# Late tiles by one-hot products, three experts loaded early, and row fetches ahead of deliveries

### What does this kernel compute?

```python
# N = 6250 nodes, 256 features, 206250 edges; 16 experts, top 2, hidden size 512
def reference(x, src, dst, ...):
    x = x + gnn(layernorm(x), edges, W, a_src, a_dst, gamma, beta)   # attention over edges, residual, norm, ELU
    x = x + ffn(layernorm(x), gate_w, gate_b, w1, b1, w2, b2, gamma, beta)
    return x

def ffn(x, gate_w, gate_b, w1, b1, w2, b2, gamma, beta):
    topk_vals, topk_idx = top_k(x @ gate_w + gate_b, 2)
    topk_w = softmax(topk_vals)
    h = relu(einsum('bsh,ehf->bsef', x, w1) + b1)
    expert_out = einsum('bsef,efh->bseh', h, w2) + b2
    sel = take_along_axis(expert_out, topk_idx[..., None], axis=2)
    y = x + sum(topk_w[..., None] * sel)
    return (y - mean(y)) / sqrt(var(y) + 1e-5) * gamma + beta
```

### What does the change do?

In the tail the entries of the last two tiles, 47 and 48 now, both come from one-hot products; only tile 46 is scattered. The constants come from VectorE and not from GpSimd. Three experts instead of two are loaded there, and the weight loads share two semaphores. In the expert stage GpSimd issues, for the first 16 tiles, the fetch before the delivery; VectorE makes the gates of tiles 0 and 1 together in step 1, and adds beta to `x_all` in steps 8 to 14 instead of 1 to 7.

```diff
-WLOADS = ((0, 2), (2, 4), (4, 8), (8, 12), (12, 16))
+DVE_HEAD = 4
+BETA_AT = 8
+WLOADS = ((0, 3), (3, 5), (5, 8), (8, 12), (12, 16))
...
+    def settle(self, dve, link, a, ps_route, place):
         dve.wait_ge(self.ranks_done, a + 1)
...
+        dve.tensor_tensor(place, self.base[:, :], ps_route[:, EXPERTS:2 * EXPERTS], ALU.add)
+        link(dve.tensor_tensor(self.base[:, :], self.base[:, :], ps_route[:, 2 * EXPERTS:3 * EXPERTS], ALU.add))
...
             pool.wait_ge(finish.listed, 16 * EXPERTS * (a - 1))
-            for n in range(2):
-                finish.scatter(pool, a - 1 + n, n)
+            finish.scatter(pool, a - 1)
             pool.wait_ge(steps, 1)
-            pool.wait_ge(finish.put, 64)
+            pool.wait_ge(finish.put, 32)
...
-            for c in range(2):
+            for c in range(4):
                 pe.matmul(ps_ids[:, 0:P], late_lane[:, c, :], late_row[:, c, :], start=(c == 0), stop=False)
...
+            finish.spots_of_listed(dve, link)
             finish.lift(dve, link, b)
-            finish.spots_of_listed(dve, link)
...
+            dve.tensor_tensor(late_row[:, :, :], lane[:, :].unsqueeze(1).to_broadcast([P, 4, P]),
+                              late_at[:, 0, :, :].rearrange("p t c -> p (t c)").unsqueeze(2).to_broadcast([P, 4, P]), ALU.is_equal)
+            link(dve.tensor_tensor(late_lane[:, :, :], lane[:, :].unsqueeze(1).to_broadcast([P, 4, P]),
+                                   late_at[:, 1, :, :].rearrange("p t c -> p (t c)").unsqueeze(2).to_broadcast([P, 4, P]), ALU.is_equal))
+            dve.tensor_tensor(late_lane[:, :, :], late_lane[:, :, :],
+                              finish.ids[:, a:b + 1, :].rearrange("p t c -> p (t c)").unsqueeze(2).to_broadcast([P, 4, P]),
                               ALU.mult).then_inc(steps, 1)
...
-            for i in range(B):
+            for i in range(DVE_HEAD * B):
+                if i + FFN_AHEAD >= B:
+                    fetch((i + FFN_AHEAD) % B, i + FFN_AHEAD, i < B)
                 if i >= FFN_LAG:
                     deliver((i - FFN_LAG) % B, (i - FFN_LAG) % 2, i - FFN_LAG)
-                if i + FFN_AHEAD >= B:
-                    fetch((i + FFN_AHEAD) % B, i + FFN_AHEAD, True)
-            with pool.Fori(1, passes) as it:
+            with pool.Fori(DVE_HEAD, passes) as it:
                 for k in range(B):
                     deliver((k - FFN_LAG) % B, (k - FFN_LAG) % 2, it * B + (k - FFN_LAG))
                     fetch((k + FFN_AHEAD) % B, it * B + k + FFN_AHEAD, False)
...
-                if not (head and i < 1):
-                    b = (k - 1) % B
...
+                if head and i == 1:
+                    weigh(0, 1, 0)
+                    weigh(1, 2, 1)
+                elif not (head and i <= 2):
+                    weigh(o, i, (k - 1) % B)
...
-                if head and 1 <= i <= NGRP:
-                    if i == 1:
+                if head and 0 <= i - BETA_AT < NGRP:
+                    if i == BETA_AT:
                         dve.wait_ge(scale_in, 16)
```

More of the change, by code:

```diff
@@ L136, in build @@
         norms = Norms(sem)
-        w_in = [sem(f"w_in{q}") for q in range(len(WLOADS))]
+        w_in = [sem(f"w_in{q}") for q in range(2)]
         weights, listers, nodes = (ctx.enter_context(ExitStack()) for _ in range(3))
@@ L1504, in __init__ @@
         self.base, self.base_i = sb("base", [P, EXPERTS]), sb("base_i", [P, EXPERTS], I32)
-        self.base_f, self.at_f, self.at_i = sb("base_f", [P, EXPERTS]), sb("at_f", [P, 2]), sb("at_i", [P, 3, 2], I32)
+        self.base_f, self.at_f, self.at_i = sb("base_f", [P, EXPERTS]), sb("at_f", [P, 2]), sb("at_i", [P, 2], I32)
         self.spots_ready, self.put = sem("spots_ready"), sem("put_l")
@@ L1606, in scale_outer, with choose @@
                                  ALU.mult, ALU.mult).then_inc(self.scale2_ready, 1)
-    def choose(self, dve, link, a, ps_route, c=0):
+    def choose(self, dve, link, a, ps_route, c=0, pick=None):
+        pick = self.pick[:, :, :] if pick is None else pick
         dve.wait_ge(self.logits_done, a + 1)
@@ L1616, in choose @@
         link(dve.tensor_copy(self.top_f[:, :], self.top_i[:, 0:2]))
-        link(dve.tensor_tensor(self.pick[:, :, :], self.expert_no[:, :].unsqueeze(1).to_broadcast([P, 2, EXPERTS]),
+        link(dve.tensor_tensor(pick, self.expert_no[:, :].unsqueeze(1).to_broadcast([P, 2, EXPERTS]),
                                self.top_f[:, :].unsqueeze(2).to_broadcast([P, 2, EXPERTS]), ALU.is_equal))
-        link(dve.tensor_tensor(self.both[:, :], self.pick[:, 0, :], self.pick[:, 1, :], ALU.add))
+        link(dve.tensor_tensor(self.both[:, :], pick[:, 0, :], pick[:, 1, :], ALU.add))
         dve.tensor_scalar(self.both_h[:, :], self.both[:, :], self.valid[:, bass.ds(a, 1)], None,
@@ L1648, in spots_of_listed @@
         link(dve.tensor_reduce(self.at_f[:, :], self.hit[:, :, :], AX.X, ALU.add))
-        dve.tensor_tensor(self.at_i[:, 0, :], self.at_f[:, :], self.rank[:, :], ALU.add).then_inc(self.spots_ready, 1)
-    def settle(self, dve, link, a, n, ps_route):
-        link(dve.tensor_tensor(self.base_f[:, :], self.base[:, :], self.expert_row[:, :], ALU.add))
+        dve.tensor_tensor(self.at_i[:, :], self.at_f[:, :], self.rank[:, :], ALU.add).then_inc(self.spots_ready, 1)
+    def settle(self, dve, link, a, ps_route, place):
         dve.wait_ge(self.ranks_done, a + 1)
[L1654 to L1659, removed]
+        dve.tensor_tensor(place, self.base[:, :], ps_route[:, EXPERTS:2 * EXPERTS], ALU.add)
+        link(dve.tensor_tensor(self.base[:, :], self.base[:, :], ps_route[:, 2 * EXPERTS:3 * EXPERTS], ALU.add))
     def weigh(self, dve, link, a, b):
@@ L1667, in weigh, with scatter @@
                                  ALU.add, ALU.mult).then_inc(self.gates_ready, 1)
-    def scatter(self, pool, a, n):
-        m = LAST if a == FULL else P
-        pool.wait_ge(self.spots_ready, n + 1)
+    def scatter(self, pool, a):
+        pool.wait_ge(self.spots_ready, 1)
         for c in range(2):
             pool.indirect_dma_start(self.lists.rearrange("(r e) -> r e", e=1),
-                                    bass.IndirectOffsetOnAxis(ap=self.at_i[0:m, n, c:c + 1], axis=0),
-                                    self.ids[0:m, a, c:c + 1], None).then_inc(self.put, 16)
+                                    bass.IndirectOffsetOnAxis(ap=self.at_i[:, c:c + 1], axis=0),
+                                    self.ids[:, a, c:c + 1], None).then_inc(self.put, 16)
     def hand_over(self, dve, a, ps_route):
@@ L1766, in load_weights @@
     eng.dma_start(w1_sb[:, e, :, :].rearrange("p e a f -> p (e a) f"),
-                  w1[e, :, :].rearrange("e (a p) f -> p (e a) f", p=P)).then_inc(w_in[q], 16)
+                  w1[e, :, :].rearrange("e (a p) f -> p (e a) f", p=P)).then_inc(w_in[q % 2], 16)
     eng.dma_start(w2_sb[:, e, :, :].rearrange("p e a f -> p (e a) f"),
-                  w2[e, :, :].rearrange("e (a p) f -> p (e a) f", p=P)).then_inc(w_in[q], 16)
+                  w2[e, :, :].rearrange("e (a p) f -> p (e a) f", p=P)).then_inc(w_in[q % 2], 16)
 def last_tiles(nc, finish, base, lists, y_rows, w1, w2, b1, w1_sb, w2_sb, b1T, w_in, put_all, get_all,
@@ L1788, in last_tiles @@
         ident = finish.ident
-        tile_of, region = right("tile_of", [P, 1], listers), right("region", [P, X1], listers)
-        lane, spare_id = right("lane5", [P, P], listers), right("spare_id", [P, P], listers)
+        lane, tile_of, region, spare_id = finish.lane, sb("tile_of", [P, 1]), sb("region", [P, X1]), sb("spare_id", [P, P])
         ps_t = pb("ps_t_l", [P, 512])
@@ L1802, in last_tiles @@
         delta = sb("delta5", [P, 3, X1])
-        before_b = sb("before_b5", [P, EXPERTS])
-        late_i = sb("late_i5", [P, 2, 2], I32)
+        before_late = sb("before_late5", [P, EXPERTS])
+        late_pick = sb("late_pick5", [P, 2, 2, EXPERTS])
+        late_place, late_hit = sb("late_place5", [P, 2, EXPERTS]), sb("late_hit5", [P, 2, 2, EXPERTS])
         late_f = sb("late_f5", [P, 2, 2])
-        late_row, late_lane = sb("late_row5", [P, 2, P]), sb("late_lane5", [P, 2, P])
+        late_i, late_at = sb("late_i5", [P, 2, 2], I32), sb("late_at5", [P, 2, 2, 2], I32)
+        late_row, late_lane = sb("late_row5", [P, 4, P]), sb("late_lane5", [P, 4, P])
         rest = sb("rest5", [P, P])
@@ L1815, in last_tiles @@
         ids_f = sb("ids_f", [P, P])
-        here = sb("here5", [P, 2, P])
         passes_f = sb("passes_f", [P, 1])
         b1_in = sem("b1_in")
-        consts, dve_chain = sem("consts5"), sem("dve_chain_l")
+        dve_chain = sem("dve_chain_l")
         steps, turned, ids_in = sem("steps5"), sem("turned5"), sem("ids_in")
@@ L1907, in _ @@
             finish.affine(dve, link, ps_affine)
+            finish.spots_of_listed(dve, link)
             finish.lift(dve, link, b)
-            finish.spots_of_listed(dve, link)
+            dve.tensor_copy(before_late[:, :], base[:, :])
```

(81 more changed lines are left out.)

### What does the profiler show before the change?

How to read it: one execution, slowest core, us unless ns; L and a number is a source line. 1 busy time by engine, 2 the same in 40 slices (tenths; PEclk the granted TensorE clock), 3 DMA queues, 4 the chain that set the end, 5 groups by cost and what they waited for, 6 DMA issues and landing times. The chain is left out here.

```text
span 2769.4 us, 43512 instructions
## 1 busy us (share of the span) xinstructions
PE 1717.3 (62%) x8887; PEld 1405.2 (51%) x8888; DVE 1748.8 (63%) x4263; ACT 1133.0 (41%) x2079; POOL 1854.7 (67%) x1936
## 2 busy tenths in 40 slices
PE   6436666556555655565556555655565558999970
PEld 4325444444444444444444444444444447998970
DVE  7646666666666666666666666666666665655657
ACT  3425344344343443443434434434344322443433
POOL 2267777777777777777777777777777724555543
PEclk9768787777777788778777777777777779999995
DMA  6444545545445455454554554545545456333346
GB/s 211 105 130 131 148 130 149 147 131 148 133 145 148 130 149 148 130 149 129 149 149 130 148 148 130 149 134 145 148 130 148 129 154 209 105 106 103 105 125 242
DMA packets 185126, 392.98 MB, mean 142 GB/s; under 512 B 50881, under 2 KB 107674, under 8 KB 178820
## 3 DMA queue, kind: packets, MB, share of 16 engines
q0 software_dynamic: 90928, 262.34, 33.8%
q1 hardware_dynamic: 71544, 109.57, 12.7%
q10 hardware_dynamic: 22620, 20.70, 2.7%
HBM read 355.94 MB, written 36.52 MB: 142 GB/s over the span
## 5 line engine op out<-in xcount | busy, mean ns | idle before, releaser
L1264 POOL DMA_INDIRECT gat<-table,idx x1627 | 1542.5, 948 | 505.6 <-issue 467.3
L1363 PE MATMUL ps_sum<-msg,hot 128*128 128x264 f32 x3322 | 1091.6, 499 | 805.7 <-DVE msg L1410 639.1
L1363 PEld LDWEIGHTS ps_sum<-msg,hot 128*128 128x128 f32 x3322 | 826.0, 255 | 1010.9 <-issue 819.2
L1410 DVE TENSOR_TENSOR msg<-gat,ps_weight 128x2304 f32<-128x2304 f32 x196 | 471.1, 2404 | 7.2 <-ACT ps_weight L1321 7.2
L1399 DVE TENSOR_TENSOR both<-gat,ps_own 128x144 f32<-128x144 f32 x196 | 57.9, 296 | 419.8 <-DMA gat<-table,idx 413.0
L1321 ACT ACTIVATE ps_weight<-score 128x72 f32<-128x72 f32 x196 | 45.1, 230 | 528.7 <-DVE score L1401 528.3
L1407 DVE TENSOR_TENSOR hot<-ps_own,rel 128x1152 f32<-128x1152 f32 x196 | 250.3, 1277 | 0.0
L2064 POOL DMA_INDIRECT chosen<-o_sb,put_at x105 | 110.8, 1056 | 167.2 <-DMA chosen<-o_sb,put_at 105.6
L2138 PE MATMUL ps_ht<-xT,w_t 128*128 128x128 f32 x1712 | 214.3, 280 | 0.0
L2138 PEld LDWEIGHTS ps_ht<-xT,w_t 128*128 128x128 f32 x1712 | 205.0, 196 | 0.2 <-issue 0.2
L2147 PE MATMUL ps_o<-w_sb,hidT 128*128 x840 | 200.3, 382 | 0.0
(11 more groups left out here) (414 smaller groups left out, 2131.0 us busy)
## 6 DMA issues: line engine op xcount, KB each, us to landing
dst_row<-dst_half SPq DMA_DIRECT2D x49, 1088.0 KB, 6.4
gat<-table,idx POOLq DMA_INDIRECT x1661
b_t<-in_L_ffn_b_dram ACTq DMA_DIRECT2D x107, 128.0 KB, 3.0
w_sb<-in_L_ffn_w_dram SPq DMA_DIRECT2D x6, 2048.0 KB, 19.9
listing<-list_f SPq DMA_DIRECT2D x736, 0.5 KB
table<-rows SPq DMA_DIRECT2D x49, 128.0 KB, 1.7
y_rows<-y SPq DMA_DIRECT2D x48, 128.0 KB
x_all<-in_x_dram SPq DMA_DIRECT2D x6, 896.0 KB, 9.0
```

Source lines behind the costliest of these rows:

```text
L1264: pool.indirect_dma_start(gat[:, GSTART[g] + k, :], None, table, bass.IndirectOffsetOnAxis(ap=idx[g][:, k:k + 1], axis=0)).then_inc(landed ...
L1363: made = pe.matmul(ps_sum[:, 0:SUM], hot[:, m, k, :], msg[:, m, k, :], start=(g == 0 and k == 0), stop=(g == NG - 1 and k == n - 1))
L1410: dve.tensor_tensor(msg[:, m, 0:n, 0:D].rearrange("p j (h d) -> p j h d", d=HD), gat[:, j:j + n, 0:D].rearrange("p j (h d) -> p j h d", d=HD),
```

### How fast was the old version?

| what | value |
|---|---|
| time before, median of 3 (lowest to highest) | 2766.82 us (2765.2 to 2769.58) |
| the profiled execution: its own time, its span | 2771.22 us, 2769.4 us |
| list computation of the last tiles (`last_tiles`) | about 2228 to 2256 us |
| expert tiles, first and last transposition | 2258.5 us, 2680.8 us |
| transposition of expert tile 11 | 2315.15 us |
| issue to landing of the four scatters (min/median/max) | 6.5/7.1/8.7 us |
| issue to landing of the first deliveries (min/median/max) | 4.0/5.9/7.3 us |
| end of the expert stage to the end of the kernel | about 80 us |

### Faster or slower?

New time over old: 1.0018, so close to no change.

The changed kernel took 2772.52 us (median of 29 runs, 2768.18 to 2779.58) against 2767.98 us for the kernel before (29 runs, 2765.2 to 2771.04): ratio 1.0018, 95% interval 1.0012 to 1.0024. It is 4.5 us slower; forecast were 4.4 us less than 2766.82, 2762.4 us, with a range up to 2767.5. The ratio falls within 0.2%, the outcome that had the largest chance (0.51), but the time lies above the range. The changed kernel's own runs scatter more, over 11.4 us against 5.8.

A forecast was written before the change was run, and what follows sets the result against it. It took a serial VectorE chain to bound the tail, and weight-busy DMA engines (94%) and deliveries the first expert tiles. 1.7 + 5 - 2.3 = 4.4 us saved gave 2762.4 us, range 2756.5 to 2767.5.

The forecast's parts named there:

- The tail: Last two node tiles: dropping two scatters and three VectorE steps brings the entry list about 1.7 us earlier.
- within 0.2%: Whole kernel: time within 0.2% of the kernel before, chance 0.51; faster had 0.42, slower 0.07.
- late products: End of the node tiles: four-column products with four matmuls, starting at about 2249.1 and ending 2.5 us later.
- The lead of the fetches: First expert tiles: two early gates, no beta add, earlier fetches and one expert less in the stream save about 5 us.
- every later step would shift along: After the first expert tiles: every step after shifts along, so the 4.4 us sum is saved at the end.
- the deliveries follow each other by landing: First expert tiles: deliveries wait for the one before, once 5.4 us; fetching first does not touch that chain.
- The adds of beta: Tiles 8 to 14: seven moved adds, VectorE's 2.6 plus 2.0 us exceeding PE's 3.8, give back 2 to 3 us.
- The other side: Whole kernel: late products and displaced adds cost more than fetches bring, 2769 us; slower had chance 0.07.

### Why was the prediction wrong?

**The cause.** The changed kernel is 4.5 us slower (2772.52 against 2767.98 us) because of its expert stage: put alone into the kernel before, that part costs 5.8 us (2773.51 against 2767.71), while the tail and the early loads alone save 2.8 us (2764.9 against 2767.71). Their sum, +3.0, is near the whole, measured at 4.1 us beside them and 4.5 in the first comparison. The loss stands in one place of the traces: between the transpositions of expert tiles 14 and 21 the changed kernel takes 34.3 and 35.0 us where the kernel before takes 26.1, and the expert stage alone takes 34.8.

**The tail: the gain right, its reason not quite.** The forecast had the entry list 1.7 us earlier, because a gather no longer held by four scatters would stop being the last thing waited for, with late products that cost more setting the end. Measured from the close of the last tile the list came after 26.9 and 27.9 us instead of 29.4, so 1.5 to 2.5 us earlier; over all traces it is 25.8 to 27.9 us with the changed tail and 28.0 to 30.5 with the old one. The four matmuls took 2.07 us, not the 2.5 assumed. The gather went out 4.9 us earlier than before, but took 4.8 us to land instead of 2.5, so the list won only half of that. In the first trace the gathered rows were ready just as the products ended; in the second they came later and TensorE waited 1.6 us for them. So the gather had not left the path. While it was under way the DMA engines moved 185 GB/s in the changed kernel and 25 before: the load of three experts instead of two is still running. That fits the longer landing, but no run took the third load away alone.

**The lead of the fetches: taken for a saving.** This is the step that failed. The forecast added 5 us for the early gates, the fetches ahead and one expert less in the stream, and said that every later step would shift along. A lead is there at tile 14 (4 to 5 us in both traces of the changed kernel), but the fetches ahead hold little of it: the tail and early loads alone, with the old order and the old gates, show 4.5 to 5 us in their one trace and keep them, and the expert stage alone shows 2 to 3. With the order undone and the adds kept late, tiles 0 to 14 took 69.8 us and the next seven 28.5; the changed kernel's first trace has 66.5 and 34.3. So the fetch ahead buys some 3 us there and costs 6 us after. At the end of the kernel, undoing the order alone gave ratio 1.0006 in place of 1.0015 to 1.0018. Two things take the lead back:

- *The order is a longer loop.* The forecast did say that the deliveries follow each other by landing and that fetching first doesn't touch this chain. It does: a fetch ahead waits for the index that VectorE writes last in its step, so the delivery behind it waits for that too, and VectorE's next step but one waits for the delivery to land. With the adds early, one turn took 8.16 us for two tiles, 4.08 a tile, against TensorE's 3.73. With the fetch ahead in every tile the kernel took 2817.97 us against 2764.55, and a tile in mid-stage 4.31 us against 3.79. While weights hold the DMA engines this doesn't show, for there (tiles 5 to 12) a tile of the changed kernel takes 4.4 to 7.8 us anyway; behind them it is the pace. The Trainium skill, in "DMA: Bandwidth & Descriptors", section "Anatomy of one DMA — SWDGE (gpsimd) path", puts most of such a DMA's fixed time on the receipt of the write, with about 2 us for the fixed part. The deliveries' 2.4 to 3.9 us from issue to landing in the steady loop are of that order, in the kernel before and with the fetch ahead in every tile alike; no run here splits them.
- *The order turns back at tile 16.* The fetch of tile 19 then stands behind two deliveries: 7.4 us lie between two fetches, TensorE waits 2.9 us, and the next transposition takes 0.69 us instead of 0.38. In the five microseconds from there the granted clock is 0.66, so part of them ran at 1.2 instead of 2.4 GHz after the wait. Of the 8 to 9 us lost between tiles 14 and 21, 4.7 to 4.8 stand before tiles 19 and 20, in both traces. With the adds early, so that none disturbs these tiles, the seven still took 31.3 us instead of 26.1, with 3.5 us of that before tile 19.

**The adds of beta: about as sized.** Forecast was 2 to 3 us given back, from VectorE's 4.6 us a tile against TensorE's 3.8. In the stretch itself that came out: with the adds late and the old order, tiles 14 to 21 took 28.5 us, and 29.0 in the kernel before with the adds moved alone, instead of 26.1. In the changed kernel VectorE's steps with an add are 4.62 us (deliveries from 2318.90 to 2332.76 us, three steps), and VectorE does not wait for a delivery in them, so this is its own work and not the loop above. At the end of the kernel the cost is looser. Moved alone in the kernel before they cost 1.1 us (2765.62 against 2764.55), with an interval that holds zero. With the adds back in steps 1 to 7 the changed kernel is 2.3 us above before (ratio 1.0006), against 4.1 to 4.5 us with them late; the intervals of these ratios touch.

**The parts do not add up one by one.** With the changed tail and loads, the old order and the adds early, the kernel is 2.8 us faster than before. Late adds on top of it make it 1.5 us slower than before, the fetch ahead on top of it 2.3 us slower, and both together 4.1 to 4.5. Either part is enough to lose what the tail won. The last three also make the gates of tiles 0 and 1 together, and the first does not. No run tried these gates alone: they act in step 1 and the losses stand behind tile 14, but a share of the first 4 to 5 us could be theirs.

**The other side, as it was put.** It was to be slower, 2769 us, because the adds and the products outweigh fetches that bring nothing. The direction came true, by another way: the products gained, the fetches did bring a lead, and the lead had to be returned with more.

**What stays open.** How much of the 6 us between the two orders in tiles 14 to 21 is the longer loop and how much the turn at tile 16 was not separated by a run: the lag before tile 19 may be partly the loop's, and only the order in all tiles was tried, which is the loop's price in full. Nor was it tried whether the fetch ahead for the tiles under the weights alone, some ten, would keep its lead.

### What carries over to other kernels?

A lead in one queue of a pipeline is worth nothing until what follows at the end has it too: look where the order or the load changes back, and ask which engine is behind there. Before two DMA issues are swapped on one queue, write down the loop that each closes (who writes its index, who waits for its landing) and its length for each of the two orders, and compare it with the pace of the busiest engine when the DMA engines are free, not when they are full. Work put into a spare stretch of an engine should be priced together with everything else that leans on that engine there. And before an issue is moved earlier, look at what the DMA engines carry at the new place: the gather here went out 4.9 us earlier and landed only 2.6 us earlier.

### What did the runs show of the hardware?

Fetches issued from GpSimd while VectorE adds 128x1792 in fp32 with both inputs in SBUF took 1.94 us instead of 0.97, seven of seven in the changed kernel. Wherever a fetch began some 0.9 us into such an add it ended about 0.85 us after the add's end (2330.51 to 2332.45 beside an add from 2329.60 to 2331.61), so nearly all of its own 0.97 us came after the add. The Trainium skill, in "SBUF — State Buffer", section "SBUF: two separate sides", says that such an operation of VectorE and a GpSimd operation that reads SBUF exclude each other on a shared port pair for the whole instruction. The times agree with that if the issue of an indirect fetch, which takes its row numbers from SBUF, is such a read; no run shows that by itself. No run shows that this doubled issue by itself moved the end.

The gather of the rows' numbers (`ids_f`) landed 2.5 to 2.6 us after its issue in the four traces with the old tail and 3.7 to 4.9 us after it in the six with the changed one, where it runs beside the load of three experts (185 GB/s against 25 in the first traces).

A single trace of the first expert tiles is good to a few microseconds only: the tail and early loads alone were 6.3 us ahead of before from `num` to the end in their trace (538.3 against 544.6 us) and 2.8 us ahead in the medians.
